# One set of column tiles for values and denominators in a decoder's second cross-attention

## The chip, the cores and the metric

The kernel runs on one core of one Trainium2 chip. The metric is the device time in microseconds (us) of one execution, as the median of several runs. A core has a matrix engine (TensorE, PE in the rows; its weight loads are listed as PEld), a vector engine (VectorE, DVE), a scalar engine (ScalarE, ACT), a general engine (GpSimd, POOL) and a queue for transfers (SyncE, SP). The engines run their own instruction lists and wait for one another at semaphores. TensorE writes to PSUM, whose banks hold 512 values of 32 bits in each of 128 partitions.

## The reference, cut to what matters

The whole is a decoder of two layers on 16 sequences of 100 tokens with 128 features. The change is in the second layer's cross-attention, from 100 tokens to a context of 1444 positions, with 16 heads of 8 features:

```python
q = jnp.einsum('btf,hfd->bhtd', x_to, Wq) + bq[None, :, None, :]
k = jnp.einsum('bsf,hfd->bhsd', x_from, Wk) + bk[None, :, None, :]
v = jnp.einsum('bsf,hfd->bhsd', x_from, Wv) + bv[None, :, None, :]
scores = jnp.einsum('bhtd,bhsd->bhts', q, k) / jnp.sqrt(jnp.float32(DH))
attn = jax.nn.softmax(scores, axis=-1)
out = jnp.einsum('bhts,bhsd->bhtd', attn, v)
concat = jnp.transpose(out, (0, 2, 1, 3)).reshape(out.shape[0], out.shape[2], H * DH)
return concat @ Wo.T + bo
```

## The kernel before

`cross_attention_1` works on one batch (one sequence) at a time. The context is cut into 12 chunks of 120 or 121 positions and the heads into two halves of eight, so a batch has 24 steps: step `s` is chunk `s % 12` of half `s // 12`. The loop over batches 1 to 14 is a loop on the chip with two batches in its body; batch 0 and batch 15 are written out. While batch `b` is weighed, the next one is prepared and the last one is finished, both in small units that a table, `plan`, deals to the steps. Each engine walks through the same steps in its own order.

One step on TensorE: `score(b, u, s)` (L1641) makes the scores of eight heads, two matmuls of 400 columns (four heads by 100 tokens), positions on the partitions, into a ring of three banks. ScalarE takes the exponential of each (L1722) into `p`. `weigh` comes two steps behind (`LAG`): `p` against the values (L1655) into `pvb`, and `p` against a block of ones (L1659) into `denb`, which gives the denominators. Each of these is a column tile, 32 columns of the array wide, that serves four heads: it multiplies all four heads' weights by all four heads' values, so a quarter of the result is of use. Two tiles for values and two for ones fill the 128 columns; the two matmuls of values and the two of ones have 400 columns each. A matmul of 32-bit values is listed as two records, called passes here, and `score`'s matmuls as one.

When the 12 chunks of a half are summed, `take_half` (L1821) on VectorE picks the heads' own parts from `pvb` and `denb` by a mask. `own_sums` and `finish` (L1829 to L1839) then add the masked parts, take the reciprocal, multiply, and add the bias of the values, features on the partitions; unit TAIL multiplies by the output weights (L1615) and adds to `x` (L1800).

The units that prepare the next batch run through three banks `aux`, unit `i` in bank `i % 3`; TensorE waits for a bank until VectorE has taken what was there three units before. Units 0 to 2 are the keys (L1601; taken by ScalarE, L1700, and VectorE, L1782), unit 3 the queries (L1605, and L1607 for `qT`; taken at L1789 and L1790), 4 to 6 the values, four chunks each (L1611, taken at L1796), 8 to 46 the 39 maxima (L1623, a matmul of 480 or 484 columns, and a reduction on VectorE, L1805), 47 the transpose of the negated maxima (L1627). In `plan` the maxima stand in steps 5 to 19, three or two in a step. In a step TensorE does all units but the last two, then `score`, a unit, `weigh`, a unit. After step 2's exponentials ScalarE also copies the queries (`qparts`, L1707) and the keys (`narrow`, L1713). The negated maxima go to a row of `qstack` by a transfer (L1568), for which the next batch's first scores wait.

Of the kernel before, what the change touches and what calls it, by code (L numbers as in the profile page):

```python
# [5 lines left out]
ALU = mybir.AluOpType  # L6
# [1447 lines left out]
def cross_attention_1(nc, k, ctxT_d, x, xT, ahead):  # L1454
# [10 lines left out]
    LAG = 2  # L1465
    TILES = -(-HEADS * L // D)
    THIRDS = [(off(0), off(4)), (off(4), off(8)), (off(8), S)]
    with Net(nc) as n:
# [5 lines left out]
        v = [n.sb(f"c1_v{u}", [SP_MAX, CH, D]) for u in range(2)]  # L1474
# [10 lines left out]
        own = n.sb("c1_own", [D, 4, L])  # L1485
        own_den = n.sb("c1_own_den", [D, 4, L])
        rden = n.sb("c1_rden", [D, L])
        cat = n.sb("c1_cat", [D, L])
        ring = n.ps("c1_ring", SLOTS)
        pvb = n.ps("c1_pvb", 1)  # L1490
        denb = n.ps("c1_denb", 1)
# [20 lines left out]
        s_cat = n.sem("c1_s_cat")  # L1512
        s_one = n.sem("c1_s_one")
        s_ones = n.sem("c1_s_ones")

        UNITS, TAIL, MAXIMA, TURN = 48, 7, 8, 47

        def unit(b, i):  # L1520
# [13 lines left out]
        first_plan = [i for i in range(UNITS) if i != TAIL]  # L1534
# [54 lines left out]
        def _(pe):  # L1589
            def do(b, u, i):  # L1590
# [37 lines left out]
                t.then_inc(s_unit, twice(b, i))  # L1628
# [16 lines left out]
            def weigh(b, u, s):  # L1645
# [6 lines left out]
                st, sp_ = c == 0, c == CH - 1  # L1652
# [32 lines left out]
            pe.wait_ge(s_ones, 2)  # L1685
# [3 lines left out]
            do(B, 0, TAIL)  # L1689

        @block.scalar
        def _(act):
# [10 lines left out]
            def keep_high_queries(b):  # L1703
                act.wait_ge(s_ufree, unit(b, 3) + 1)
# [32 lines left out]
        def _(pool):  # L1737
            def stack_queries(b, u):

                pool.wait_ge(s_ufree, unit(b, 3) + 1)  # L1740
# [23 lines left out]

            set_ones(0)
# [3 lines left out]
            set_ones(1)  # L1769
            batches(pool, batch)  # L1770

        @block.vector
        def _(dve):
            def take(b, u, i):
# [10 lines left out]
                elif i == 3:  # L1785
                    if not (isinstance(b, int) and b == -1):
                        dve.wait_ge(s_q16, j)
                        dve.wait_ge(s_qlow, j)
                    dve.tensor_scalar(qT[:, :], bank[:, 4 * L:5 * L], k["bq2"][:, 0:1], HD1 ** -0.5, ALU.add, ALU.mult)  # L1789
# [3 lines left out]
                elif i < TAIL:  # L1793
                    c = 4 * (i - 4)
# [3 lines left out]
                elif i == TAIL:  # L1798
# [278 lines left out]
```

## Time and profile before

| | us |
|---|---|
| median of 3 runs | 2927.8 |
| lowest and highest run | 2924.2 and 2929.75 |
| span of the profiled execution, first to last instruction | 2923.1 |
| share of the span in which PE, DVE, ACT, POOL are busy | 92%, 67%, 45%, 36% |

The profiled execution's time outside its span is not listed; the median of the runs is 4.7 us above the span. Busy shares are means over many stages. The second cross-attention lies between about 1908 and 2706 us of the span.

### The profile page before, as it was taken

Reading aid. Unit: us, or ns where it says so; the run is one execution under the profiler, and the core shown is the slowest. Engines: PE = TensorE matmul, PEld = TensorE weight load, DVE = VectorE, ACT = ScalarE, POOL = GpSimd, SP = SyncE. Lnnn points to the kernel's source line nnn. Section 1 sums busy time; section 2 is a strip of 40 time slices with the busy share of each in tenths; the row PEclk is TensorE's granted clock in tenths of the full one; section 3 lists DMA queues with packets and bytes.
Section 4 is the critical chain, followed back from the end, with each engine's and each line's share of the span. In section 5 each row is a group of like instructions: output and inputs, shape, how many; then the busy total and the mean of one; then the engine's idle time right before and its main releaser. Section 6 shows DMA issues by size and latency. Waiting matters only on the chain. (4 is left out here: it accounts for less than half of the span.)

```text
span 2923.1 us, 43119 instructions
## 1 busy us (share of the span) xinstructions
PE 2679.4 (92%) x13308; PEld 1774.7 (61%) x13308; DVE 1957.4 (67%) x3296; ACT 1325.7 (45%) x2183; POOL 1049.1 (36%) x639
## 2 busy tenths in 40 slices
PE   7869999999999999999999688679999999999797
PEld 6747776777777777777777466433434444443575
DVE  4576776766667766677766689777767676764312
ACT  0045444554445544455444255225555555555443
POOL 0025555545555455554555467130101011110211
PEclk6589999999999999999999799779999999999798
DMA  2020000000000000000000000052323232220000
GB/s 88 0 85 1 21 21 22 21 2 21 21 22 21 2 21 21 22 21 2 21 11 1 0 1 0 1 150 52 72 51 71 51 71 56 66 53 19 1 0 11
DMA packets 24540, 87.13 MB, mean 30 GB/s; under 512 B 8336, under 2 KB 10708, under 8 KB 23652
## 3 DMA queue, kind: packets, MB, share of 16 engines
q1 hardware_dynamic: 23932, 84.91, 11.2%
q8 instruction: 86, 1.41, 0.2%
q14 instruction: 90, 0.74, 0.1%
q10 hardware_dynamic: 432, 0.07, 0.0%
HBM read 48.55 MB, written 0.82 MB: 17 GB/s over the span
## 5 line engine op out<-in xcount | busy, mean ns | idle before, releaser
L795 POOL TENSOR_TENSOR acc<-acc,p 120x800 f32<-120x800 f32 (+1 forms) x320 | 607.9, 1900 | 583.4 <-ACT p L733 578.6
L647 PE MATMUL pvb<-p,ctxN 120*128 120x400 f32 (+1 forms) x1536 | 584.6, 502 | 12.7 <-issue 11.3
L862 DVE TENSOR_TENSOR p<-ring,krs 120x800 f32<-120x800 f32 (+1 forms) x384 | 379.3, 988 | 226.9 <-PE ring L637 216.6
L1722 ACT ACTIVATE c_p<-c_ring 120x400 f32<-120x400 f32 (+1 forms) x768 | 344.6, 500 | 348.1 <-PE c_ring L1641 348.1
L712 ACT ACTIVATE sq<-knb 121x512 f32<-121x512 f32 (+1 forms) x372 | 222.3, 598 | 587.0 <-PE knb L570 322.4
L733 ACT ACTIVATE p<-p,bias 120x800 f32<-120x800 f32 (+1 forms) x384 | 367.8, 958 | 151.3 <-DVE p L862 150.9
L1805 DVE TENSOR_REDUCE c_mx<-c_aux 128x1 f32<-128x480 f32 (+3 forms) x624 | 376.4, 653 | 59.2 <-PE c_aux L1623 46.4
L647 PEld LDWEIGHTS pvb<-p,ctxN 120*128 120x128 f32 (+1 forms) x1536 | 288.9, 190 | 160.4 <-issue 15.7
L635 PE MATMUL ring<-qp_high,ctx_high 128*120 128x400 f32 (+1 forms) x768 | 348.7, 454 | 6.0 <-DVE p L862 5.1
L1655 PE MATMUL c_pvb<-c_p,c_v 120*32 120x400 f32 (+1 forms) x1536 | 332.2, 511 | 0.0
L1659 PE MATMUL c_denb<-c_p,ones 120*32 120x400 f32 (+1 forms) x1536 | 332.2, 511 | 0.0
L637 PE MATMUL ring<-qp_high,ctx_low 128*120 128x400 f32 (+1 forms) x768 | 265.6, 346 | 0.0
L636 PE MATMUL ring<-qp_low,ctx_high 128*120 128x400 f32 (+1 forms) x768 | 265.5, 346 | 0.0
L1743 POOL TENSOR_TENSOR c_q<-head_of,c_qT 128x1600 bf16<-128x1600 f32 x16 | 45.8, 2864 | 597.4 <-DVE c_qall L1790 597.4
L1641 PE MATMUL c_ring<-c_qstack,c_kstack 97*120 97x400 f32 (+1 forms) x768 | 257.3, 416 | 2.8 <-DMA c_qstack<-c_neg 2.6
L807 DVE TENSOR_REDUCE kss<-sq 120x8 f32<-120x512 f32 (+1 forms) x384 | 246.9, 663 | 4.5 <-ACT sq L712 4.1
L1623 PE MATMUL c_aux<-c_k,c_q 128*128 128x480 bf16 (+3 forms) x624 | 220.7, 387 | 6.5 <-DVE c_mx L1805 4.8
L568 PE MATMUL knb<-wk_high,ctx_high 128*121 128x512 f32 (+1 forms) x372 | 180.4, 485 | 19.0 <-DMA ctxN<-in_ctxN 10.4
L1641 PEld LDWEIGHTS c_ring<-c_qstack,c_kstack 97*120 97x120 f32 (+1 forms) x768 | 127.7, 185 | 104.4 <-ACT c_p L1722 75.9
L1623 PEld LDWEIGHTS c_aux<-c_k,c_q 128*128 128x128 bf16 (+1 forms) x624 | 51.4, 98 | 214.6 <-DVE c_mx L1805 172.2
L886 DVE RECIPROCAL rden<-rden 128x200 f32<-128x200 f32 x128 | 177.9, 1392 | 0.0
L635 PEld LDWEIGHTS ring<-qp_high,ctx_high 128*120 128x120 f32 (+1 forms) x768 | 140.9, 183 | 47.5 <-issue 10.9
(248 smaller groups left out, 4294.7 us busy)
## 6 DMA issues: line engine op xcount, KB each, us to landing
c_kstack<-c_khigh SPq DMA_DIRECT2D x128, 180.5 KB, 3.9
ctx_in<-in_ctxT SPq DMA_DIRECT2D x16, 722.0 KB, 4.2
c_ctxT<-in_ctxT SPq DMA_DIRECT2D x16, 722.0 KB, 4.1
c_kstack<-c_klow SPq DMA_DIRECT2D x64, 180.5 KB, 3.8
ctxN<-in_ctxN SPq DMA_DIRECT2D x16, 720.0 KB
w_up<-in_w_up SPq DMA_DIRECT2D x2, 2048.0 KB
w_down<-in_w_down SPq DMA_DIRECT2D x1, 2048.0 KB
w_down<-in_w_down SPq DMA_DIRECT2D x1, 1024.0 KB
```

What stands on the lines that cost most here:

```text
L635: pe.matmul(dst, ctx_high[u][:, at], qp_high[u][:, heads], start=True, stop=False)
L637: t = pe.matmul(dst, ctx_low[u][:, at], qp_high[u][:, heads], start=False, stop=True)
L647: t = pe.matmul(pvb[:, a, 0:4 * L], ctxN[u][0:rows(c), c, :], p[s % 4][0:rows(c), a * 4 * L:(a + 1) * 4 * L], start=(c == 0), stop=(c == C ...
L733: act.activation(p[s % 4][0:r, :], p[s % 4][0:r, :], ACT.Exp, bias=bias[u][0:r, c:c + 1]).then_inc(s_exp, 1)
L795: pool.tensor_tensor(acc[half][0:r, :], acc[half][0:r, :], p[s % 4][0:r, :], ALU.add).then_inc(s_acc, 1)
L862: dve.tensor_tensor(p[s % 4][0:r, :].rearrange("p (a h l) -> p a h l", a=2, h=4), ring[0:r, 2 * (i % 2):2 * (i % 2) + 2, 0:4 * L].rearrang ...
L1623: t = pe.matmul(aux[0:m, bank, 0:hi - lo], q16[:, t_ * D:t_ * D + m], k16[:, lo:hi], start=True, stop=True)
L1641: t = pe.matmul(ring[0:r, i % SLOTS, 0:4 * L], kstack[u][0:STACK + 1, g, off(c):off(c) + r], qstack[u][:, 4 * g * L:4 * (g + 1) * L], star ...
L1655: pe.matmul(pvb[32 * g:32 * g + 32, 0, 0:4 * L], v[u][0:r, c, 32 * g:32 * g + 32], p[s % 4][0:r, a * 4 * L:(a + 1) * 4 * L], start=st, sto ...
L1659: t = pe.matmul(denb[32 * q:32 * q + 32, 0, 0:4 * L], k["ones"][0:r, 0:32], p[s % 4][0:r, a * 4 * L:(a + 1) * 4 * L], start=st, stop=sp_)
L1722: act.activation(p[s % 4][0:r, a * 4 * L:(a + 1) * 4 * L], ring[0:r, (2 * s + a) % SLOTS, 0:4 * L], ACT.Exp).then_inc(s_exp, 1)
L1805: dve.tensor_reduce(mx[0:m, t_, part:part + 1], bank[0:m, 0:hi - lo], AX_X, ALU.max).then_inc(s_ufree, 1)
```

## The change

The values of a head get a ninth column of ones and seven of zeros, so a head takes 16 columns and two heads one column tile of 32. A tile then sums values and denominators of its two heads together, over 200 columns (two heads by 100 tokens); four such tiles serve the eight heads of a half, and the tiles against the block of ones go. Each half has a bank of its own. `take_half` copies 128 x 200 sums to SBUF as they are. Dividing is done with tokens on the partitions: unit TURN_SUMS transposes the four blocks of sums, VectorE takes the reciprocals and multiplies the own parts into `cat`, unit TURN_CAT transposes `cat`, VectorE copies it, and unit OUT multiplies by the output weights. The bias of the values is added when the values are taken from `aux`. `qT` becomes a unit of its own. The maxima stand in steps 6 to 19. GpSimd writes the zeros and ones once, before batch 0.

```diff
-        v = [n.sb(f"c1_v{u}", [SP_MAX, CH, D]) for u in range(2)]
+        v = [n.sb(f"c1_v{u}", [SP_MAX, CH, HEADS, VW]) for u in range(2)]
...
-        pvb = n.ps("c1_pvb", 1)
-        denb = n.ps("c1_denb", 1)
+        pvb = n.ps("c1_pvb", 2)
...
-        plan = {0: [0], 1: [1], 2: [2, 3], 3: [4, 5], 4: [6], 5: [TAIL], 21: [TURN]}
-        FIRST, AFTER = 5, 20
+        plan = {0: [0], 1: [1], 2: [2, 3], 3: [4, 5], 4: [6, TURN_SUMS], 5: [LAST_V, TURN_CAT], 6: [OUT], 21: [TURN]}
+        FIRST, AFTER = 6, 20
...
-                    sp.wait_ge(s_unit, unit(b - 1, TAIL))
+                    sp.wait_ge(s_unit, unit(b - 1, LAST_V) + 1)
                     load(b + 2, u)
...
-                    t = pe.matmul(aux[:, bank, 4 * L:5 * L], k["wq2"][:, :], tokens, start=True, stop=True)
+                elif i == QT:
+                    t = pe.matmul(aux[:, bank, 0:L], k["wq2"][:, :], xT[:, bass.ds((b + 1) * L, L)],
                                   start=True, stop=True)
...
-                elif i == TAIL:
-                    pe.wait_ge(s_cat, b)
-                    t = pe.matmul(aux[0:L, bank, 0:D], cat[:, :], k["wo2T"][:, :], start=True, stop=True)
+                elif i == TURN_SUMS:
+                    pe.wait_ge(s_take, 2 * b)
+                    for j in range(4):
+                        t = pe.transpose(aux[0:L, bank, j * D:(j + 1) * D],
+                                         pvs[:, j // 2, (j % 2) * L:(j % 2 + 1) * L], k["ident"][:, :])
+                elif i == TURN_CAT:
+                    pe.wait_ge(s_ufree, unit(b, TURN_SUMS) + 1)
+                    t = pe.transpose(aux[:, bank, 0:L], cat[:, :], k["ident"][0:L, 0:L])
+                elif i == OUT:
+                    pe.wait_ge(s_ufree, unit(b, TURN_CAT) + 1)
+                    t = pe.matmul(aux[0:L, bank, 0:D], catT[:, :], k["wo2T"][:, :], start=True, stop=True)
...
-                for a in range(2):
-                    g = 2 * half + a
-                    pe.matmul(pvb[32 * g:32 * g + 32, 0, 0:4 * L], v[u][0:r, c, 32 * g:32 * g + 32],
-                              p[s % 4][0:r, a * 4 * L:(a + 1) * 4 * L], start=st, stop=sp_)
-                for a in range(2):
-                    q = (2 * half + a + 2) % 4
-                    t = pe.matmul(denb[32 * q:32 * q + 32, 0, 0:4 * L], k["ones"][0:r, 0:32],
-                                  p[s % 4][0:r, a * 4 * L:(a + 1) * 4 * L], start=st, stop=sp_)
+                for q in range(4):
+                    h = 8 * half + 2 * q
+                    t = pe.matmul(pvb[32 * q:32 * q + 32, half, 0:2 * L],
+                                  v[u][0:r, c, h:h + 2, :].rearrange("p h e -> p (h e)"),
+                                  p[s % 4][0:r, q * 2 * L:(q + 1) * 2 * L], start=(c == 0), stop=(c == CH - 1))
...
+            def pad_values(u):
+
+                pool.wait_ge(s_ones, u + 2)
+                pool.memset(v[u][:, :, :, HD1:VW], 0.0).then_inc(s_pad, 1)
+                pool.wait_ge(s_pad, u + 1)
+                pool.memset(v[u][:, :, :, HD1:HD1 + 1], 1.0).then_inc(s_ones, 1)
...
-                    dve.tensor_copy(v[u][0:r, c:c + 4, :].rearrange("p c d -> p (c d)"), bank[0:r, :])\
-                       .then_inc(s_ufree, twice(b, i))
+                    dve.tensor_tensor(v[u][0:r, c:c + 4, :, 0:HD1],
+                                      bank[0:r, :].rearrange("p (c h d) -> p c h d", c=4, h=HEADS),
+                                      bv_rows[0:r, :].rearrange("p (h d) -> p h d", h=HEADS).unsqueeze(1)
+                                      .to_broadcast([r, 4, HEADS, HD1]), ALU.add).then_inc(s_ufree, counts(b, i))
+                elif i == TURN_SUMS:
+                    sums = bank[0:L, :].rearrange("l (a y q e) -> l a y q e", a=2, y=2, q=4)
+                    parts = cat[:, :].rearrange("l (a q y d) -> l a q y d", a=2, q=4, y=2)
+                    for y in range(2):
+                        dve.reciprocal(rden[:, y, :, :], sums[:, :, y, :, VW * y + HD1]).then_inc(s_fin, 1)
+                    for y in range(2):
+                        dve.wait_ge(s_fin, 2 * (b - 1) + y + 1)
+                        t = dve.tensor_tensor(parts[:, :, :, y, :], sums[:, :, y, :, VW * y:VW * y + HD1],
+                                              rden[:, y, :, :].unsqueeze(3).to_broadcast([L, 2, 4, HD1]), ALU.mult)
...
+                elif i == TURN_CAT:
+                    dve.tensor_copy(catT[:, :], bank[:, 0:L]).then_inc(s_ufree, 1)
...
-                lo = 64 * half
-                for dst, src, at in ((own, pvb, lo), (own_den, denb, 64 - lo)):
-                    dve.wait_ge(s_pv, NS * b + CH * (half + 1))
-                    t = dve.tensor_tensor(dst[lo:lo + 64, :, :],
-                                          src[at:at + 64, 0, 0:4 * L].rearrange("p (j l) -> p j l", j=4),
-                                          over_heads(k["head_in_four"][at:at + 64, :], L), ALU.mult)
-                t.then_inc(s_take, 1)
...
+                dve.wait_ge(s_pv, NS * b + CH * (half + 1))
+                dve.tensor_copy(pvs[:, half, :], pvb[:, half, 0:2 * L]).then_inc(s_take, 1)
```

`own_sums` and `finish` are removed with their calls.

## Rows read from the trace of the kernel before

**Rows 1.** Windows: us, busy of PE, PEld, DVE, ACT, POOL, granted clock, DMA.

```profile
1927.30:1937.40 10.10, 10.10 (x19) 1.87 (x18) 10.10 (x19) 0.00 (x0) 4.38 (x1) 0.50 0.98 337
...
1949.30:2666.78 717.48, 704.89 (x4816) 297.72 (x4819) 519.01 (x877) 374.90 (x795) 107.63 (x90) 1.00 0.26 61
...
2187.86:2235.74 47.88, 47.00 (x323) 19.82 (x322) 34.92 (x59) 25.00 (x54) 7.18 (x6) 1.00 0.26 58
2201.75:2230.26 28.51, 28.28 (x194) 10.56 (x196) 24.66 (x42) 13.57 (x31) 1.43 (x2) 1.00 0.15 31
```

**Rows 2.** Who waited for whom, 1950 to 2700 us: total, times, longest.

```profile
ACT c_p L1722 <- PE c_ring L1641: 321.1, 366, 2.7
```

**Rows 3.** Timeline of PE in a step without units: start, duration.

```profile
2232.34 0.62 PE L1641 MATMUL c_ring<-c_qstack,c_kstack 97*120 97x400 f32 x2
2232.89 0.53 PE L1655 MATMUL c_pvb<-c_p,c_v 120*32 120x400 f32 x2
2232.91 0.53 PE L1659 MATMUL c_denb<-c_p,ones 120*32 120x400 f32 x2
2233.25 0.51 PE L1655 MATMUL c_pvb<-c_p,c_v 120*32 120x400 f32 x2
...
2233.70 0.63 PE L1641 MATMUL c_ring<-c_qstack,c_kstack 97*120 97x400 f32 x2
```

**Rows 4.** Timeline of ACT: steps 2 to 7, then 20, 0 and 1.

```profile
2192.20 0.90 ACT L1722 ACTIVATE c_p<-c_ring 121x400 f32<-121x400 f32 x2 [0.70 <-PE c_ring L1641]
...
2195.74 0.54 ACT L1707 ACTIVATE c_qparts<-c_qall 96x400 fp32r<-96x400 f32 x1 [2.06 <-DVE c_qall L1790]
...
2197.47 0.87 ACT L1722 ACTIVATE c_p<-c_ring 121x400 f32<-121x400 f32 x2
2198.67 0.90 ACT L1722 ACTIVATE c_p<-c_ring 120x400 f32<-120x400 f32 x2 [0.33 <-PE c_ring L1641]
2202.05 0.90 ACT L1722 ACTIVATE c_p<-c_ring 120x400 f32<-120x400 f32 x2 [2.48 <-PE c_ring L1641]
2203.96 0.90 ACT L1722 ACTIVATE c_p<-c_ring 120x400 f32<-120x400 f32 x2 [1.02 <-PE c_ring L1641]
2205.67 0.90 ACT L1722 ACTIVATE c_p<-c_ring 120x400 f32<-120x400 f32 x2 [0.81 <-PE c_ring L1641]
...
2230.16 0.90 ACT L1722 ACTIVATE c_p<-c_ring 120x400 f32<-120x400 f32 x2 [1.11 <-PE c_ring L1641]
...
2235.73 0.90 ACT L1722 ACTIVATE c_p<-c_ring 121x400 f32<-121x400 f32 x2 [0.47 <-PE c_ring L1641]
...
2237.91 0.90 ACT L1722 ACTIVATE c_p<-c_ring 121x400 f32<-121x400 f32 x2 [0.70 <-PE c_ring L1641]
```

**Rows 5.** Timeline of DVE: the first batch's maxima, and within a batch.

```profile
1922.74 22.16 DVE L1805 TENSOR_REDUCE c_mx<-c_aux 128x1 f32<-128x484 f32 x39 [1.33 <-PE c_aux L1623]
...
2193.70 0.72 DVE L1782 SCALAR_TENSOR_TENSOR c_klow<-c_aux,bk,c_khigh 128x480 fp32r<-128x480 f32 x1 [0.26 <-ACT c_khigh L1700]
...
2195.14 0.56 DVE L1790 SCALAR_TENSOR_TENSOR c_qall<-c_aux,c_qbias 96x400 f32<-96x400 f32 x1
...
2219.81 5.41 DVE L1805 TENSOR_REDUCE c_mx<-c_aux 128x1 f32<-128x484 f32 x9
```

**Rows 6.** Timeline of PE: transposes, first scores, queries, values, output.

```profile
125.81 3.63 PE L295 MATMUL hid_turned<-ident,hidden 128*100 128x128 f32 x16 [0.74 <-PEq L54]
...
1948.27 0.99 PE L1641 MATMUL c_ring<-c_qstack,c_kstack 97*121 97x400 f32 x2 [2.63 <-DMA c_qstack<-c_neg]
...
2193.71 0.93 PE L1605 MATMUL c_aux<-xT,wq_thrice 128*96 x8
...
2198.47 1.04 PE L1611 MATMUL c_aux<-wv,c_ctxT 128*120 128x128 f32 x8
...
2200.96 0.43 PE L1615 MATMUL c_aux<-wo2T,c_cat 128*100 128x128 f32 x2 [0.64 <-DVE c_cat L1839]
```

**Rows 7.** Groups by form: count, busy us, mean ns, idle before.

```profile
L831 DVE COPY qblk<-qb 64x400 f32<-64x400 f32 x32 | 18.1, 567 | 23.5 <-PE qb L589 22.1
...
L1444 DVE TENSOR_TENSOR la_o<-la_banks,la_rnrm 100x128 f32<-100x128 f32 x16 | 3.7, 285 | 0.2
```

More of the change, by code:

```diff
@@ L1484, in cross_attention_1 @@
         p = [n.sb(f"c1_p{j}", [SP_MAX, HALF]) for j in range(4)]
[L1485 to L1488, printed above, removed]
+        pvs = n.sb("c1_pvs", [D, 2, 2 * L])
+        rden = n.sb("c1_rden", [L, 2, 2, 4])
+        cat = n.sb("c1_cat", [L, D])
+        catT = n.sb("c1_catT", [D, L])
         ring = n.ps("c1_ring", SLOTS)
-        pvb = n.ps("c1_pvb", 1)
-        denb = n.ps("c1_denb", 1)
+        pvb = n.ps("c1_pvb", 2)
         aux = n.ps("c1_aux", SLOTS)
@@ L1511, in cross_attention_1, with counts @@
         s_fin = n.sem("c1_s_fin")
-        s_cat = n.sem("c1_s_cat")
         s_one = n.sem("c1_s_one")
         s_ones = n.sem("c1_s_ones")
-        UNITS, TAIL, MAXIMA, TURN = 48, 7, 8, 47
+        s_pad = n.sem("c1_s_pad")
+        s_half = n.sem("c1_s_half")
+        UNITS, MAXIMA, TURN = 51, 11, 50
+        QALL, QT, LAST_V = 3, 4, 8
+        VALUES = {5: 0, 6: 1, 8: 2}
+        TURN_SUMS, TURN_CAT, OUT = 7, 9, 10
+        TAIL = [TURN_SUMS, TURN_CAT, OUT]
         def unit(b, i):
             if isinstance(b, int) and b >= B - 1:
-                return UNITS * B + b - (B - 1)
+                return UNITS * B + len(TAIL) * (b - (B - 1)) + TAIL.index(i)
             return UNITS * (b + 1) + i
-        def twice(b, i):
-            return 2 if isinstance(b, int) and b <= 0 and i == TAIL - 1 else 1
-        plan = {0: [0], 1: [1], 2: [2, 3], 3: [4, 5], 4: [6], 5: [TAIL], 21: [TURN]}
-        FIRST, AFTER = 5, 20
+        def counts(b, i):
+            if not (isinstance(b, int) and b <= 0):
+                return 1
+            return {TURN_SUMS - 1: 2, LAST_V: 3}.get(i, 1)
+        plan = {0: [0], 1: [1], 2: [2, 3], 3: [4, 5], 4: [6, TURN_SUMS], 5: [LAST_V, TURN_CAT], 6: [OUT], 21: [TURN]}
+        FIRST, AFTER = 6, 20
         for i in range(3 * TILES):
             plan.setdefault(FIRST + i * (AFTER - FIRST) // (3 * TILES), []).append(MAXIMA + i)
-        first_plan = [i for i in range(UNITS) if i != TAIL]
+        first_plan = [i for i in range(UNITS) if i not in TAIL]
         block = n.ctx.enter_context(nc.Block())
@@ L1547, in planned @@
             for i in plan.get(s, []):
-                if tail if i == TAIL else prep:
+                if tail if i in TAIL else prep:
                     yield i
@@ L1688, in _ @@
                 weigh(B - 1, 1, s)
-            do(B, 0, TAIL)
+            for i in TAIL:
+                do(B, 0, i)
         @block.scalar
@@ L1792, in take @@
                                              op1=ALU.add).then_inc(s_ufree, 1)
-                elif i < TAIL:
-                    c = 4 * (i - 4)
-                    r = rows(c)
-                    dve.tensor_copy(v[u][0:r, c:c + 4, :].rearrange("p c d -> p (c d)"), bank[0:r, :])\
-                       .then_inc(s_ufree, twice(b, i))
-                elif i == TAIL:
+                elif i == QT:
+                    if not (isinstance(b, int) and b == -1):
+                        dve.wait_ge(s_q16, j)
+                    dve.tensor_scalar(qT[:, :], bank[:, 0:L], k["bq2"][:, 0:1], HD1 ** -0.5, ALU.add,
+                                      ALU.mult).then_inc(s_ufree, 1)
+                elif i in VALUES:
+                    c = 4 * VALUES[i]
+                    r = rows(c)
+                    dve.tensor_tensor(v[u][0:r, c:c + 4, :, 0:HD1],
[11 more added lines that the diff above has]
+                                              rden[:, y, :, :].unsqueeze(3).to_broadcast([L, 2, 4, HD1]), ALU.mult)
+                        if y:
+                            t.then_inc(s_ufree, 1)
+                        else:
+                            t.then_inc(s_half, 1)
+                elif i == TURN_CAT:
+                    dve.tensor_copy(catT[:, :], bank[:, 0:L]).then_inc(s_ufree, 1)
+                elif i == OUT:
                     xb = x[:, bass.ds(b - 1, 1), :].rearrange("l b d -> l (b d)")
@@ L1844, in batch @@
                         take_half(b - 1, 1)
-                    if s == 3 and tail:
-                        own_sums(b - 1)
-                    if s == 4 and tail:
-                        finish(b - 1)
                     if s == CH + LAG:
@@ L1862, in _ @@
             take_half(B - 1, 1)
-            own_sums(B - 1)
-            finish(B - 1)
-            take(B, 0, TAIL)
+            for i in TAIL:
+                take(B, 0, i)
 def decoder(nc, a, out):
@@ L1896, in decoder @@
             k[name] = load(name, [D, 1])
-        for name in ("bq1", "bk2", "bq2", "bv2"):
+        for name in ("bq1", "bk2", "bq2"):
             k[name] = load(name, [D, 1])
@@ L1901, in decoder @@
         k["rank_row"] = row("rank_row", E)
+        bv_rows = load("bv2_rows", [SP_MAX, D], a["bv2"].rearrange("d o -> (d o)").partition_broadcast(SP_MAX))
         k["pick"] = load("pick", [D, E])
```

44 lines of the change are left out of this document (17 added, 27 removed).

## The prediction

> **What bounds it now.** I read first the windows of busy time and clock over the second cross-attention, then the chain of waits there, and then one batch on PE, ACT and DVE in the timeline. Fifteen batches, from the first exponential of batch 0 to the first of batch 15, take 717.48 us, and one in the middle 47.88 us; the granted clock is 1.00 (2.4 GHz) throughout [rows 1]. In that batch PE is busy 47.00 of 47.88 us, DVE 34.92, ACT 25.00 [rows 1], and the longest true wait is ACT's for scores: 321.1 us in 366 times [rows 2]. (POOL's longer waits for a batch's queries are idle time of an engine with little to do.) So PE sets the pace, but not with equal margin everywhere. I cut the batch at the exponentials (I call the pair of step s exp(s)) [rows 4]:
>
> - exp(2) to exp(3): 5.27 us. After exp(2) ACT is held by the key copies and waits 2.06 us for DVE's `qall` (L1790).
> - exp(3) to exp(4): 1.20 us. Nothing else is in the way here, so this is the loop score, exponential, next score by itself: score(s+1) needs exp(s)'s first half.
> - exp(4) to the first maximum on DVE: 3.08 us, to 2201.75, where the fourth window begins [rows 1, 4].
> - The 39 maxima, first start to last end: 28.51 us, DVE busy 24.66 of them [rows 1]. Steps with three maxima take 1.91 us and with two 1.71 [rows 4]: they differ by one matmul of PE, not by a reduction of DVE, so PE sets them.
> - Last maximum (2230.26) to exp(0): 5.47 us, four steps of 1.39 us on average.
> - exp(0) to exp(2): 4.35 us, of which the first step is 2.18 [rows 4].
>
> The sum is 47.88.
>
> **What one step of `weigh` costs.** In a step without other units the scores start at 2232.34, the four tiles' first passes together at 2232.89 to 2232.91, the second ones at 2233.25, and the next scores at 2233.70 [rows 3]. So scores take 0.55 us of PE and `weigh` 0.81: two passes of 0.36 and about 0.09 to leave. The four tiles run at once, two of them in the same PSUM bank. After the change there are again four tiles in two passes, over 200 columns for 400. 400 columns at two cycles each would be 0.333 us at 2.4 GHz, which leaves 0.03 of the 0.36 as overhead; a pass over 200 should take 0.19 to 0.20 and `weigh` 0.46 (from 0.81). Bounds: nothing gained, if a pass were bound by its issue or weight loads, and 0.40, if the whole 0.81 halved. I take 0.35 saved, since the starts in the rows are 0.01 us apart and so not what a pass waits for.
>
> **Step by step.** Times are relative to the batch in the rows.
>
> 1. exp(2) to exp(3). `weigh` ends 0.35 sooner and `wq2`'s two matmuls have become their own unit, so the eight `wq2_thrice` matmuls (0.93 us from 2193.71 [rows 6]) end near 2194.3. DVE reaches `qall` when `klow` is done at 2194.42; before it began at 2195.14, after the `qT` operation that is now behind it [rows 5]. The chain through `qparts` and `narrow` to exp(3) moves by 0.72: 4.55.
> 2. exp(3) to exp(4): 1.20 as before. The queries, a `weigh` and the first values fit on PE ahead of it, as exp(3) is set by ACT.
> 3. exp(4) to the first maximum. Score(4) starts 0.66 before exp(4); 0.46 later the eight value matmuls start and hold PE 0.97 (1.04 with their drain [rows 6]), then `weigh` 0.46, then the four transposes of TURN_SUMS. Sixteen like them, one record each, took 3.63 us [rows 6], 0.23 each, and bound the four at 0.9; a record of the value matmuls over as many columns takes 0.97 / 8 = 0.12. I take 0.11 each, near the latter, as this loop runs at full clock: 0.45. Score(5) so starts 1.7 after exp(4). Then values again and `weigh` to 3.55, where TURN_CAT starts. DVE has by then done the reciprocals and the two products: a product of 100x128 with broadcast heads takes 0.285 [rows 7], here it is 64 columns; I take 0.75 for the four with their waits. What is late is the copy to `catT`: DVE is busy with the last values until about 3.95 (0.7 for 512 columns, by the 0.567 of a copy of 400 [rows 7]), copies 0.25, and PE waits some 0.5 us at OUT. Behind that wait on PE stand the first maximum, score(6) and so exp(6). OUT starts at 4.2; before, output matmul (2200.96 [rows 6]) to first maximum (2201.75) was 0.8, so the first maximum comes 5.03 after exp(4), 1.95 later than now. This is the price of dividing token-major: two more handovers between PE and DVE.
> 4. The 39 maxima. PE's steps become 1.56 and 1.36 us; the plan now has 14 steps, eleven with three and three with two: 21.2 us. DVE needs for 39 maxima back to back 22.16 us, as the preparation of the first batch shows, where nothing else runs; and in the loop nine came in 5.41 us while PE scored and weighed beside them [rows 5]. To that comes one half's copy: 200 columns lie between 0.285 (128 columns) and 0.567 (400) [rows 7]; I take 0.36. DVE: 22.5. The two are so near each other that I add 0.3: 22.8. DVE becomes the bound here, and 0.35 saved in 14 steps is not what is gained but 5.7.
> 5. Last maximum to exp(0). With DVE the bound, PE stands at a full ring of three banks and issues the last maximum three reductions of 0.57 before the end, less the handover: 1.64; exp(20) falls 0.75 before the end of the last maximum, exp(21) 0.45 behind it, exp(22) to exp(0) at the 1.20 of the loop: 4.05. The row of negated maxima must land before score(0): PE sat 2.63 us between the end of that transpose and the first score behind the DMA [rows 6]; here 2.8 lie between them, so it is just hidden.
> 6. exp(0) to exp(2): PE sets both steps, 0.35 less each, and the second has a little slack: 3.6.
>
> Sum: 4.55 + 1.20 + 5.03 + 22.8 + 4.05 + 3.6 = 41.2, against 47.88: 6.65 saved, 14 times: 93. Batch 0 has no tail, so none of step 3's transposes and wait: 47.2 becomes 39.8, 7.4 saved. Batch 15 has no preparation: 23 steps go from 1.37 to 1.20, 3.9, less 0.3 for the tail's transposes. The preparation loses 0.3 by the split unit. What follows the last `weigh` I count at nothing (some 2 us may be won).
>
> Nothing is counted for: the value products for copies (one DVE pass each, off the path but for the one in step 3); POOL's four memsets, which run while DVE does the first 39 maxima (PE waits for these before it starts a batch; DVE was busy with them without a gap although POOL worked 4.38 us of that window [rows 1]); the row load of `bv2`, one more among the loads of the recurrence; twice the width of `v`; the removed sums and divisions on DVE, 6 us a batch, of which only step 1, half a copy in step 4 and the wait before OUT are on the path. SP's load of the next context waits for the last values, as now, and is needed a batch later.
>
> All: 93 + 7.4 + 3.6 - 0.3 = 103.7 off the span of 2923.1: 2819.4, and with the 4.7 us by which the median of the runs, 2927.8, exceeds that span, 2824.
>
> **Rivals.**
>
> *The reductions do not run back to back.* For: in the loop DVE is busy 24.66 of 28.51 us [rows 1], the nine in a row are its longest run. If the maxima take 25 us, 2.2 more in 15 batches, it is 2857. Against: those nine ran at 0.57 each with scores and weights between their matmuls [rows 5], and scores and `weigh` are now 1.0 us together, less than two reductions.
>
> *The tiles do not get twice as cheap.* If a pass keeps a floor by issue or weight loads, PE stays the bound. With one of the two passes unchanged `weigh` is 0.64, the steps 1.74 and 1.54, the maxima 24.0, and steps 1, 3 and 6 lose 0.7: 1.9 a batch more, 2852. With 0.81 unchanged, nothing is left but DVE's shorter work against the new transposes: about 2915. Against it: the four starts of a pass lie within 0.02 us of each other [rows 3], so neither issue nor weight loads hold them apart there. The Trainium skill (TensorE: Matmul & The Clock Gate, "Wait — 56ns, not 53.3ns?") tells of a floor of about 62 ns per matmul where the sequencer decodes in microcode. By it eight matmuls would start over 0.43 us, `weigh` would take about 0.7, and I estimate the sum at 2865, where the rows give 2824. The trace speaks against it within a burst, with starts 0.01 us apart [rows 3]; how a longer run of short matmuls goes no row shows.
>
> *The handovers cost more.* Each of TURN_SUMS, TURN_CAT and OUT has PE wait for DVE. If the four small DVE operations take 1.5 us more than I say, PE waits at TURN_CAT too and the batch loses 1.5 to 2: 2850.
>
> *Slower: the clock falls in the maxima.* PE now waits for DVE in each of these steps. In the preparation, where PE does only the maxima at DVE's pace, the clock is 0.50 [rows 1]. At 1.2 GHz a three-maxima step would need about 2.9 us of PE, the 14 steps 39 us, 16 more a batch: 3050. It decides from about 40% of that stretch on at half clock. Against: PE keeps scores and weights there, 21.2 of 22.8 us, and in the batches, each with 0.88 us without a matmul, the clock stayed at 1.00 [rows 1]. The Trainium skill (the same page, "A second HAM failure mode: psum-queue depth-cycling") tells of a kernel that cycled PSUM banks, whose short idles let the clock swing although each matmul looked fast. By that rule the time would be toward 3050; the trace of before, with the same three banks, shows no swing.
>
> **How the numbers follow.** Forecast 0.50, with a range of its own of 2810 to 2838 (the 0.3 and 0.5 us of steps 3 and 4 either way); reductions slower 0.15; handovers 0.13; tiles not halved 0.12; clock 0.05; better than 2806, if step 3 has no wait and the end wins its 2 us, 0.05. Left out below 2806 and above 2866 are about 2 in 10. Faster by over 0.2% (5.9 us, about what a measurement of this kernel can tell from no change): 0.93; same 0.02, tiles unchanged and the handovers dearer; slower 0.05, the clock.
>
> **What would show it.** `weigh` at 0.46 from start to next scores; steps of 1.20 where there are no units; 39 maxima in under 23.5 us with DVE's idle gone and PE's weight loads waiting for DVE; exp(3) 4.55 behind exp(2); a wait of about 0.5 us on PE before OUT; batch period 41.2; clock 1.00. Wrong would be a period over 44, a pass still near 0.36, or a clock under 1 in the batches.

## The result, and the profile after

The changed kernel takes 2835.26 us (median of 4 runs, 2830.91 to 2837.0) against 2926.0 of the kernel before on the same chip (4 runs): a ratio of 0.9694, with 95% between 0.9676 and 0.9713. The forecast was 2824, with a range of 2806 to 2866. The time lies in the range, and in the narrower one of 2810 to 2838 near its upper end; 11 us of the gain forecast did not come. The profiled execution took 2833.85 us with a span of 2831.9, which is 91.2 under the span before, where the working had 103.7.

First the windows of the kernel after: the fifteen batches of the loop, one batch in the middle, its 39 maxima. They answer to [rows 1]; columns as there.

```profile
1950.15:2579.95 629.80, 606.98 (x4886) 311.29 (x4889) 440.45 (x848) 374.84 (x796) 107.77 (x90) 1.00 0.30 69
2160.19:2202.14 41.95, 40.46 (x328) 20.79 (x327) 29.46 (x57) 24.99 (x54) 7.19 (x6) 1.00 0.29 67
2174.58:2197.36 22.78, 22.78 (x186) 10.40 (x186) 22.60 (x41) 12.67 (x29) 0.00 (x0) 1.00 0.14 28
```

The loop went from 717.48 to 629.80 us and the batch from 47.88 to 41.95. In the maxima DVE is now busy 22.60 of 22.78 us, where it was 24.66 of 28.51: it has become the bound of this stretch. PE shows busy all the time and yet waits, which only the chain of waits in the same stretch shows (total, times, longest):

```profile
PEld c_aux L1641 <- DVE c_mx L1849: 6.7, 27, 0.3
```

The clock is 1.00 in all three windows. ACT in the same batch answers to [rows 4]; the pairs below are exp(2), the queries' narrowing, exp(3) to exp(6), and exp(20) to exp(0) of the next batch.

```profile
2163.88 0.90 ACT L1737 ACTIVATE c_p<-c_ring 121x400 f32<-121x400 f32 x2 [0.37 <-PE c_ring L1659]
...
2166.62 0.54 ACT L1722 ACTIVATE c_qparts<-c_qall 96x400 fp32r<-96x400 f32 x1 [1.28 <-DVE c_qall L1812]
...
2168.36 0.87 ACT L1737 ACTIVATE c_p<-c_ring 121x400 f32<-121x400 f32 x2
2169.56 0.90 ACT L1737 ACTIVATE c_p<-c_ring 120x400 f32<-120x400 f32 x2 [0.33 <-PE c_ring L1659]
2171.85 0.90 ACT L1737 ACTIVATE c_p<-c_ring 120x400 f32<-120x400 f32 x2 [1.39 <-PE c_ring L1659]
2174.83 0.90 ACT L1737 ACTIVATE c_p<-c_ring 120x400 f32<-120x400 f32 x2 [2.08 <-PE c_ring L1659]
...
2197.26 0.90 ACT L1737 ACTIVATE c_p<-c_ring 120x400 f32<-120x400 f32 x2 [0.78 <-PE c_ring L1659]
2198.49 0.90 ACT L1737 ACTIVATE c_p<-c_ring 120x400 f32<-120x400 f32 x2 [0.32 <-PE c_ring L1659]
...
2202.14 0.90 ACT L1737 ACTIVATE c_p<-c_ring 121x400 f32<-121x400 f32 x2 [0.32 <-PE c_ring L1659]
```

DVE answers to [rows 5]: the queries, the last values, the copy that OUT waits for, and the maxima.

```profile
2166.02 0.57 DVE L1812 SCALAR_TENSOR_TENSOR c_qall<-c_aux,c_qbias 96x400 f32<-96x400 f32 x1
...
2172.73 0.69 DVE L1823 TENSOR_TENSOR c_v<-c_aux,bv_rows 120x512 f32<-120x512 f32 x1 [0.65 <-PE c_aux L1621]
2173.45 0.26 DVE L1841 COPY c_catT<-c_aux 128x100 f32<-128x100 f32 x1
...
2174.58 7.58 DVE L1849 TENSOR_REDUCE c_mx<-c_aux 128x1 f32<-128x484 f32 x13
...
2187.74 0.35 DVE L1863 COPY c_pvs<-c_pvb 128x200 f32<-128x200 f32 x1
2188.01 9.35 DVE L1849 TENSOR_REDUCE c_mx<-c_aux 128x1 f32<-128x480 f32 x16
```

And PE at the two places that decide the verdict: the output projection, and the last maxima. They answer to [rows 3, 6].

```profile
2173.10 0.31 PE L1630 MATMUL c_aux<-ident,c_cat 100*128 100x100 f32 x1
2173.76 0.46 PE L1633 MATMUL c_aux<-wo2T,c_catT 128*100 128x128 f32 x2 [0.35 <-DVE c_catT L1841]
...
2194.12 0.55 PE L1672 MATMUL c_pvb<-c_p,c_v 120*32 120x200 f32 x8
2194.60 0.39 PE L1641 MATMUL c_aux<-c_k,c_q 128*64 128x484 bf16 x1
2194.92 0.62 PE L1659 MATMUL c_ring<-c_qstack,c_kstack 97*120 97x400 f32 x2
2195.48 0.39 PE L1641 MATMUL c_aux<-c_k,c_q 128*64 128x480 bf16 x1
2195.80 0.55 PE L1672 MATMUL c_pvb<-c_p,c_v 120*32 120x200 f32 x8
2196.28 0.39 PE L1641 MATMUL c_aux<-c_k,c_q 128*64 128x480 bf16 x1
2196.60 0.63 PE L1659 MATMUL c_ring<-c_qstack,c_kstack 97*120 97x400 f32 x2
```

`weigh` holds PE from 2194.12 to the next matmul at 2194.60: 0.48 us, forecast 0.46. Cut at the same points as the prediction, the batch reads:

| part of the batch | before | forecast | after |
|---|---|---|---|
| 1. exp(2) to exp(3) | 5.27 | 4.55 | 4.48 |
| 2. exp(3) to exp(4) | 1.20 | 1.20 | 1.20 |
| 3. exp(4) to the first maximum | 3.08 | 5.03 | 5.02 |
| 4. the 39 maxima | 28.51 | 22.8 | 22.78 |
| 5. last maximum to exp(0) | 5.47 | 4.05 | 4.78 |
| 6. exp(0) to exp(2) | 4.35 | 3.6 | 3.69 |
| sum | 47.88 | 41.2 | 41.95 |

Five terms are within 0.1 us; the fifth is 0.73 longer than forecast. Over the program, the cuts at the first exponentials of batch 0, 1 and 15, at the last exponential and at the end give:

| stretch | forecast gain | measured gain |
|---|---|---|
| up to exp(0) of batch 0 | -0.3 | -0.85 |
| batch 0 | 7.4 | 4.78 (46.93 to 42.15) |
| 14 batches | 93 | 82.9 (47.90 to 41.97 on average) |
| batch 15, to its last exponential | 3.6 | 1.96 (31.63 to 29.67) |
| behind it | 0 | 2.48 (224.73 to 222.25) |
| sum | 103.7 | 91.3 |

The first row is smaller than what the same start-up varies by from one kernel to the next (exp(0) of batch 0 fell between 1944.72 and 1951.60 in the eleven profiles of this study). The second largest shortfall, batch 0, has the same fifth term in it (5.49 to 5.04), and two more: its exp(0) to exp(2) did not get shorter at all (4.45 to 4.44, ACT waits for the key matmuls there), and its first maximum came 2.04 us later behind exp(4) (1.93 to 3.97) although it has no transposes: by `plan` the first maxima move from step 5 to step 6, and the third value unit from step 4 to step 5, here too.

### The profile page after: what moved, and what is told of

It is laid out like the page before. It is cut to its first block and busy times, and to the rows that moved or that the text cites. A ratio compares the mean times of both kernels' runs of the same rounds, so it can differ in the third digit from the quotient of the medians.

```text
span 2831.9 us, 43328 instructions
## 1 busy us (share of the span) xinstructions
PE 2576.1 (91%) x13388; PEld 1790.0 (63%) x13388; DVE 1871.6 (66%) x3264; ACT 1325.4 (47%) x2183; POOL 1052.9 (37%) x643
## 5 line engine op out<-in xcount | busy, mean ns | idle before, releaser
L1849 DVE TENSOR_REDUCE c_mx<-c_aux 128x1 f32<-128x480 f32 (+3 forms) x624 | 358.2, 644 | 3.9 <-PE c_aux L1641 0.9
L1659 PE MATMUL c_ring<-c_qstack,c_kstack 97*120 97x400 f32 (+1 forms) x768 | 251.0, 408 | 23.7 <-ACT c_p L1737 16.1
L1672 PE MATMUL c_pvb<-c_p,c_v 120*32 120x200 f32 (+1 forms) x3072 | 210.3, 345 | 0.2 <-ACT c_p L1737 0.2
L1659 PEld LDWEIGHTS c_ring<-c_qstack,c_kstack 97*120 97x120 f32 (+1 forms) x768 | 120.9, 184 | 81.6 <-ACT c_p L1737 72.2
L636 PEld LDWEIGHTS ring<-qp_low,ctx_high 128*120 128x120 f32 (+1 forms) x768 | 141.5, 184 | 38.4 <-issue 35.4
L1641 PEld LDWEIGHTS c_aux<-c_k,c_q 128*128 128x128 bf16 (+1 forms) x624 | 59.2, 97 | 147.1 <-DVE c_mx L1849 118.6
```

The lines of the kernel that those rows point to most:

```text
L636: pe.matmul(dst, ctx_high[u][:, at], qp_low[u][:, heads], start=False, stop=False)
L1641: t = pe.matmul(aux[0:m, bank, 0:hi - lo], q16[:, t_ * D:t_ * D + m], k16[:, lo:hi], start=True, stop=True)
L1659: t = pe.matmul(ring[0:r, i % SLOTS, 0:4 * L], kstack[u][0:STACK + 1, g, off(c):off(c) + r], qstack[u][:, 4 * g * L:4 * (g + 1) * L], star ...
L1849: dve.tensor_reduce(mx[0:m, t_, part:part + 1], bank[0:m, 0:hi - lo], AX_X, ALU.max).then_inc(s_ufree, 1)
```

## Experiments

The theories. *Mine*: the gain is the halved pass, until DVE's reductions take over; what is missing in the fifth term was lost by PE, which does not stand a full ring ahead of DVE when the last maximum comes. *First rival*: the reductions are the whole bound and PE plays no part. *Second rival*: the gain is DVE's shorter work in the loop (no masks, sums and divisions), not PE's. In the tables below a batch is always the sixth, of the same place as above.

**e1: the narrow output undone.** The changed kernel with 400 columns in each pass, the moving operand read twice; everything else of the change stays.

```
-t = pe.matmul(pvb[32*q:32*q+32, half, 0:2*L], ..., p[s%4][0:r, q*2*L:(q+1)*2*L], ...)
+t = pe.matmul(pvb[32*q:32*q+32, half, 0:4*L], ...,
+              p[s%4][0:r, q*2*L:(q+1)*2*L].unsqueeze(1).to_broadcast([r, 2, 2*L]), ...)
```

> The kernel after, but each of the four tiles streams its 200 columns twice in one matmul of 400 columns (the second half lies beside the first and is not used); all else, VectorE's shorter work among it, stays. Theory (the gain is TensorE's halved passes): a pass takes 0.36 us again, weigh 0.81, TensorE is the bound again, the 39 maxima take 26 to 28 us, the batch 46 to 47.5, the kernel 2900 to 2920. Rival (the gain is VectorE's shorter masks, sums and division): the batch stays under 43 and the kernel under 2850.

Measured: 2930.46 us (10 runs), 1.0026 of before [1.0017, 1.0035]. It is no faster than before but a little slower; the expectation was 10 to 30 us too low. PE, and the windows of the batch and its maxima:

```profile
2232.63 0.88 PE L1672 MATMUL c_pvb<-c_p,c_v 120*32 120x400 f32 x8
2233.44 0.62 PE L1659 MATMUL c_ring<-c_qstack,c_kstack 97*120 97x400 f32 x2
```

```profile
2188.45:2236.83 48.38, 47.57 (x328) 20.48 (x327) 30.68 (x57) 25.06 (x54) 7.18 (x6) 1.00 0.25 56
2204.53:2231.35 26.82, 26.82 (x184) 10.10 (x186) 23.74 (x41) 12.71 (x29) 0.00 (x0) 1.00 0.08 16
```

`weigh` is back at 0.81 (2232.63 to 2233.44). So 200 columns less in two passes are 0.33 us, 0.165 a pass, and the number of tiles alone explains nothing. The batch is 0.50 longer than before: the fewer DVE passes and the calmer maxima (26.82 for 28.51) do not pay for the later first maximum (5.69 for 3.08). All of the gain, and 7.6 us more (1.0026), hangs on the halved pass. What that pass would give beside DVE's old work, no run tested.

**e4: DVE's relief alone.** The kernel before, with the masks, the two sums, the reciprocal, the division and the bias replaced by one copy for each half and one for the result, so that DVE has nearly as little to do as after the change while PE keeps its 400 columns. It leaves out the denominators, the sums and the bias.

```
-for dst, src, at in ((own, pvb, lo), (own_den, denb, 64 - lo)): ... tensor_tensor(..., ALU.mult)
+dve.tensor_copy(own[lo:lo+64, 0:2, :], pvb[lo:lo+64, 0, 0:2*L]...)
 ...
-(two reductions, reciprocal, product, bias)
+dve.tensor_copy(cat[:, :], own[:, 0, :])
```

> The kernel before, but with VectorE's masks, sums and division left out: a half is taken by one copy of 200 columns and the result by one copy (it leaves out the denominators, the sums over the masked parts and the bias of the values). TensorE's tiles stay at 400 columns. Theory (VectorE's work there is off the path but for the take in step 14 and the wait ahead of the output): 0.4 and 0.7 us a batch, the kernel 2906 to 2914. Rival (VectorE's shorter work is most of the gain): 2865 or less.

Measured: 2904.57 us (4 runs), 0.9939 [0.9924, 0.9954].

```profile
2182.08:2228.83 46.75, 46.74 (x323) 19.85 (x322) 30.17 (x53) 24.99 (x53) 7.17 (x6) 1.00 0.26 58
```

1.1 us a batch came, as expected (the kernel lies 1.4 us under the range given), against 5.9 by the change. DVE's busy time fell from 34.92 to 30.17, below which the changed kernel lies by only 0.7, and the period hardly followed: the second rival falls.

**e3: reductions over half their columns.** The changed kernel, each maximum taken over half of its positions.

```
-dve.tensor_reduce(mx[...], bank[0:m, 0:hi - lo], AX_X, ALU.max)
+dve.tensor_reduce(mx[...], bank[0:m, 0:(hi - lo) // 2], AX_X, ALU.max)
```

> The kernel after, but each reduction looks at only half of the columns of a maximum (it leaves out half of the positions), so VectorE takes about 0.4 us for one instead of 0.65. Theory (VectorE is the bound in the maxima, TensorE only 1.0 to 1.4 us behind it): the maxima of a batch fall from 22.8 to 21.4 to 21.8 us, the batch to about 40.8, the preparation loses 6 to 8 us, the kernel comes to about 2811. First rival (TensorE is the bound already): only the preparation gains, 2828. Second rival (VectorE is the bound by far): up to 9.8 us a batch, below 2740.

Measured: 2820.39 us (4 runs), 0.9646 [0.9631, 0.9661]; the batch 41.32. The window of its maxima, and who waited there:

```profile
2169.59:2191.47 21.88, 21.88 (x180) 9.95 (x178) 15.14 (x41) 12.61 (x28) 0.00 (x0) 1.00 0.14 30
```

```profile
DVE c_mx L1849 <- PE c_aux L1641: 6.1, 17, 0.5
...
PEld c_aux L1641 <- DVE c_mx L1849: 0.6, 2, 0.3
```

The kernel lies between the theory and the first rival. The wait changed sides: DVE waits for PE, and the maxima still take 21.88 of 22.78 us. DVE bounds them, and PE is only 0.9 us behind. So neither theory has it whole: with DVE out of the way, maxima and end together take 21.88 + 5.05 = 26.93 us, which is still more than the 22.8 + 4.05 = 26.85 that the forecast had for a kernel bound by DVE. PE itself was mis-costed. Where, the steps show: they are 1.58 and 1.38 us, near the 1.56 and 1.36 of the forecast, except for the last two before exp(20), 1.58 and 1.67 where two maxima cost 1.38 elsewhere. The preparation, from its first reduction to exp(0) of batch 0, became 4.1 us shorter and not 6 to 8 (22.44 for 26.56): its reductions took 12.37 us for 22.15, but the first scores then waited 8.4 us, by the profile for the row of negated maxima, where it was 2.6.

**e2: a full last tile.** The 1600 rows of queries are 12.5 tiles of 128, so the last three maxima are matmuls with 64 columns of weights. In this kernel the queries are filled with zeros to 13 whole tiles.

```
-q16 = n.sb("c1_q16", [D, HEADS * L], BF16)
+q16 = n.sb("c1_q16", [D, TILES * D], BF16)     # filled once: pool.memset(q16[:, HEADS*L:], 0.0)
-m = min(D, HEADS * L - t_ * D)
+m = D
```

> The kernel after, but the 13th tile of queries is filled with zeros to 128 columns, so its three maxima's matmuls are as wide as the others. Theory (the 0.7 us a batch that the forecast missed between the last maximum and the next batch is TensorE stopping around the three 64-column matmuls): scores start 0.03 us behind a maximum there too, the last maximum is issued earlier, exp(20) comes about 0.5 before the end of the last reduction instead of 0.1, the batch takes 41.2 to 41.5, the kernel 2824 to 2830. Rival (TensorE is late there only because the last step has two maxima): no change, 2835.

Measured: 2826.57 us (5 runs), 0.9672 [0.9658, 0.9685], about 9 us below the changed kernel by its median, 6.4 by the ratios, and within the theory's 2824 to 2830. The batch is 41.47. PE at the same place:

```profile
2191.17 0.55 PE L1675 MATMUL c_pvb<-c_p,c_v 120*32 120x200 f32 x8
2191.66 0.38 PE L1644 MATMUL c_aux<-c_k,c_q 128*128 128x484 bf16 x1
2191.70 0.71 PE L1662 MATMUL c_ring<-c_qstack,c_kstack 97*120 97x400 f32 x2
2192.24 0.38 PE L1644 MATMUL c_aux<-c_k,c_q 128*128 128x480 bf16 x1
2192.55 0.55 PE L1675 MATMUL c_pvb<-c_p,c_v 120*32 120x200 f32 x8
```

Behind a maximum with 128 columns of weights the scores start 0.04 us later (2191.66 to 2191.70); behind one with 64 they start 0.32 later (2194.60 to 2194.92 and 2196.28 to 2196.60 above). From a maximum's start over the scores to the next matmul are 0.58 us here (2191.66 to 2192.24) and 0.88 there (2194.60 to 2195.48): the matmul that is half as wide costs PE up to 0.3 us more where scores follow. Where `weigh` follows, it costs nothing (0.31 here, 2192.24 to 2192.55, and 0.32 there, 2195.48 to 2195.80). The last two steps fell from 1.57 and 1.68 to 1.38 each, the maxima from 22.78 to 22.57 and the end from 4.78 to 4.50. That is 0.48 a batch, of which 0.28 lies in the fifth term, and 0.45 of its 0.73 stays. The Trainium skill (TensorEngine Tiling (Array Packing), "Tiling Modes", Key Properties) says that going from one tiling mode to another drains TensorE, whereas another tile of the same mode does not. The rows fit this, with 0.32 against 0.04 us, though the trace shows the columns of the weights and names no mode.

**e8: the full tile in the kernel before.** The same edit as e2, without the change.

> The kernel before, with the 13th tile filled to 128 columns alone. Theory (the stops around the three 64-column matmuls are TensorE's time, whichever kernel): steps 18 and 19 become 1.7 like the others (they were 1.91 and 2.01), 0.5 to 0.7 us a batch, the kernel 7 to 11 us below before. Rival (that time appears only where VectorE is the bound): no change.

Measured: 2915.37 us (10 runs), 0.9975 of before [0.9966, 0.9985], 7.5 us less, as the theory had it. Steps 18 to 20 on ACT:

```profile
2219.11 0.90 ACT L1725 ACTIVATE c_p<-c_ring 120x400 f32<-120x400 f32 x2 [1.00 <-PE c_ring L1644]
2220.81 0.90 ACT L1725 ACTIVATE c_p<-c_ring 120x400 f32<-120x400 f32 x2 [0.80 <-PE c_ring L1644]
2222.51 0.90 ACT L1725 ACTIVATE c_p<-c_ring 120x400 f32<-120x400 f32 x2 [0.80 <-PE c_ring L1644]
```

The steps are 1.70 and 1.70; before they were 1.91 and 2.00. So the stop was in the kernel before as well, and its exp(20) at 2230.16, 0.10 ahead of the end of the maxima [rows 1, 4], carried it, unread.

**e5: the last values ahead of the transposes.** Step 3 put the wait at OUT down to DVE, busy with the last values; their unit also stands between the two transposes on PE. Here it moves one step forward, the second values' unit goes ahead of score(4), where PE waits 0.79 us for the exponential, and TURN_CAT comes behind `weigh` of its step.

```
-VALUES = {5: 0, 6: 1, 8: 2};  TURN_SUMS = 7
+VALUES = {5: 0, 6: 1, 7: 2};  TURN_SUMS = 8
-plan = {..., 4: [6, TURN_SUMS], 5: [LAST_V, TURN_CAT], 6: [OUT], ...}
+plan = {..., 4: [6, LAST_V, TURN_SUMS], 5: [TURN_CAT], 6: [OUT], ...}
```

> The kernel after, with the second values' unit ahead of score(4), where TensorE waits 0.8 us for the exponential, the third values' unit behind score(4), TURN_SUMS behind that weigh, and TURN_CAT behind weigh in step 5. Theory (the path from exp(4) to the first maximum is TensorE's own work plus the wait before OUT): one values' unit of 0.97 us leaves that path, the wait before OUT stays at about 0.5 us; the first maximum comes about 0.8 us sooner, the batch takes 41.1 to 41.3, the kernel is 10 to 13 us faster than after, 2822 to 2825 by the runs of its first measurement. Rival (what the path loses there comes back in the maxima, where TensorE is nearly the bound): less than 4 us gained.

Measured: 2820.71 us (5 runs), 0.9654 [0.9637, 0.967]; the batch 41.07, and exp(4) to the first maximum 4.14 instead of 5.02. That is a little better than expected.

```profile
2169.31 0.55 PE L1672 MATMUL c_pvb<-c_p,c_v 121*32 121x200 f32 x8
2169.79 0.30 PE L1630 MATMUL c_aux<-ident,c_cat 100*128 100x100 f32 x1
2170.45 0.46 PE L1633 MATMUL c_aux<-wo2T,c_catT 128*100 128x128 f32 x2 [0.35 <-DVE c_catT L1843]
```

The other parts of the batch stayed within 0.02 us. The wait at OUT kept its 0.35, although DVE is free when TURN_CAT ends: it is the way from PE to DVE and back (transpose, copy of 0.26, output), not DVE's values, that PE waits for.

**e6: scores into that wait.** e5, and the scores of step 6 ahead of OUT.

> The kernel of the values moved early, and in step 6 score(6) stands ahead of OUT, so that TensorE has work while catT is copied. Theory (the wait before OUT is exposed, 0.5 us a batch): the batch takes 40.6 to 40.9, the kernel 5 to 8 us less than with the values moved alone. Rival (the first maximum sets the stretch and comes no sooner, as OUT still waits for catT): less than 3 us.

Measured: 2816.88 us (5 runs), 0.9636 [0.962, 0.9652]; the batch 40.96.

```profile
2169.32 0.30 PE L1630 MATMUL c_aux<-ident,c_cat 100*128 100x100 f32 x1
2169.50 0.63 PE L1659 MATMUL c_ring<-c_qstack,c_kstack 97*120 97x400 f32 x2
2169.98 0.46 PE L1633 MATMUL c_aux<-wo2T,c_catT 128*100 128x128 f32 x2
```

The wait is gone (OUT 0.66 behind the start of TURN_CAT as before, with the scores in between), exp(6) comes 0.9 earlier, and yet only 0.1 a batch is left of it: the first maximum is no earlier (4.16 for 4.14), and DVE bounds from there on. That is 1.5 us in 14 batches, 3.8 by the medians of the runs: a result nearer the rival's (less than 3) than the theory's (5 to 8).

**e7: all of it.** e6 with the full tile of e2, and with ACT's two waits in batches 0 and 15 written in the other order.

> Values early, score(6) ahead of OUT, the 13th tile filled to 128 columns, and in batches 0 and 15 ScalarE waits for the scores first and for the buffer second, so that the score's semaphore no longer costs an instruction of its own. By the theory the parts add: 0.5 us a batch from the tile, 0.8 and 0.4 from the order, and steps of 1.22 instead of 1.28 in batch 15: batch 40.1 to 40.5, the kernel 24 to 30 us below after, about 2808. Rival (they share one slack): no better than the best part by more than 5 us.

Measured: 2812.23 us (5 runs), 0.9618 [0.9601, 0.9635], 23 us below the changed kernel by the medians; the batch 40.44. The parts add, 0.48, 0.88 and 0.11 to 1.47 of the 1.51 us a batch, though the kernel stays just short of the 24 to 30 expected; the rival falls. ACT in batch 15, first of the changed kernel, then of e7:

```profile
2600.65 0.90 ACT L1737 ACTIVATE c_p<-c_ring 120x400 f32<-120x400 f32 x2 [0.39 <-PE c_ring L1659]
2601.93 0.90 ACT L1737 ACTIVATE c_p<-c_ring 120x400 f32<-120x400 f32 x2 [0.38 <-PE c_ring L1659]
```

```profile
2581.17 0.90 ACT L1750 ACTIVATE c_p<-c_ring 120x400 f32<-120x400 f32 x2 [0.32 <-PE c_ring L1662]
2582.38 0.90 ACT L1750 ACTIVATE c_p<-c_ring 120x400 f32<-120x400 f32 x2 [0.32 <-PE c_ring L1662]
```

The step is 1.28 in the first and 1.22 in the second, as in the loop. The order of the waits did that: in e2, e5 and e6, without it, batch 15 still takes 29.6 to 29.7 us to its last exponential, in e7 28.5.

**e9: the maxima over fifteen steps.** e7 with the maxima spread over one step more, which gives each step of PE less to do.

```
-FIRST, AFTER = 6, 20
+FIRST, AFTER = 6, 21
```

> All changes of e7, and the maxima spread over steps 6 to 20 instead of 6 to 19. Theory (VectorE and TensorE are within 3% of each other in the maxima, and TensorE idles about 0.2 us in each of the four steps behind them): the stretch keeps its 22.5 us as VectorE's work is the same, and only three steps of 1.22 follow; but the row of negated maxima then lands 3.2 to 3.3 us behind the last maximum, so score(0) waits for it and of the 1.22 only 0.5 to 0.7 is won: batch 39.7 to 40.0, 7 to 10 us below e7. Rival (the row's transfer is later than that, or TensorE is the bound): within 3 us of e7 or slower.

Measured: 2808.3 us (5 runs), 0.9605 [0.9592, 0.9618]; the batch 40.20, the fastest of all. PE at the end of the maxima, and DVE there:

```profile
2188.73 0.27 PE L1648 MATMUL c_aux<-ident,c_negmx 128*13 128x128 f32 x1 [0.70 <-DVE c_negmx L1868]
```

```profile
2178.03 10.32 DVE L1864 TENSOR_REDUCE c_mx<-c_aux 128x1 f32<-128x484 f32 x18
2188.39 0.20 DVE L1868 TENSOR_REDUCE c_negmx<-c_mx 128x13 f32<-128x39 f32 x1
```

Exp(0) now comes 4.16 behind the last maximum (4.50 in e7), but the maxima take 22.52 (22.42), and the batch won 0.24 and not the 0.4 to 0.7 expected. The kernel is 3.9 us below e7 by the medians, between the 7 to 10 of the theory and the 3 of the rival. The negated row's transfer is not the reason, as PE waits for it only once, ahead of batch 0 (2.6 us). The transpose of the negated maxima stands ahead of `weigh` in step 21, and PE waits 0.70 us there for the negated maxima, which DVE has only just made. Whether the transpose placed one step later would give that back was not tried.

## Why the prediction came out as it did

- **What bounds, and where the gain is.** Shown. Without the halved pass nothing is gained (e1: 2930.46), and DVE's relief on its own gives little (e4: 18 us). `weigh` 0.48 for 0.46.
- **Steps 1, 2 and 6** (4.55, 1.20, 3.6): measured 4.48, 1.20, 3.69.
- **Step 3**, the price of the token-major division: 5.02 for 5.03, the term with the most parts in it. One part was misread: the wait at OUT, 0.35 for 0.5, was put down to DVE being busy with the last values. e5 takes the values away and the wait stays. What the values did cost is time on PE and DVE ahead of TURN_CAT, 0.88 us.
- **Step 4**: the maxima are DVE's, 22.78 for 22.8, in two runs of 23 (the first 13 in 7.58 us) and 16 (9.35) without a gap in the timeline, with a half's copy between them. The size is in part luck: the forecast added 0.3 to DVE's 22.5 because PE is near, and 0.2 of that is the 64-column tile, which it did not know of (22.57 in e2).
- **Step 5 failed.** It said that "PE stands at a full ring of three banks and issues the last maximum three reductions of 0.57 before the end", 1.64, so that exp(20) falls 0.75 before the end. The last maximum was issued 1.08 before the end (2196.28 to 2197.36), and exp(20) came 0.10 before it. The four steps behind it are 1.22 each for 1.20. Together 0.73 a batch, 10.2 us in 14 batches. Two things took the place of the full ring. The stops of the 64-column tile, shown by e2 and e8: without them exp(20) is 0.38 before the end, 0.28 of the 0.73, and the maxima are 0.2 shorter. And, argued from the steps of e2 and not tested by itself, PE's own pace: the last two steps hold two maxima each (from score to score), which take PE 1.38 and DVE 1.13, so its lead melts by 0.25 in each, from 1.64 to 1.14; in e2 the last maximum is issued 1.15 before the end. The stop was to be read in the trace of before: steps 18 and 19 there are 1.91 and 2.00 long where 1.71 was quoted for two maxima, and the second ended in a row that the prediction used for nothing but its start (2230.16 [rows 4]).
- **Batch 0** (7.4 forecast, 4.78 measured): the forecast started from 47.2 us, where the trace of before has 46.93. Its terms 1, 4, 5 and 6 sum to 8.6 and left 1.2 for the maxima's move by one step, which cost 2.04 (e7, with the third values earlier, still has 3.65 from exp(4) to the first maximum, for 1.93 before). Step 6's 0.75 did not come, since ACT waits for the key matmuls there, and the end came 0.45 earlier for 1.42.
- **Batch 15**: its steps fell to 1.28, not to the 1.20 of the loop, and e7 shows the reason: ACT's wait for the scores. What follows the last exponential, counted at nothing with "some 2 us may be won", gave 2.48: the output matmul starts 4.20 behind it, for 6.32 before. All these misses make 12.5 us on the span (2831.9 for 2819.4), and 11.3 on the median, which lies 3.4 above the profiled span and not 4.7. That difference of 1.3 and the 2.48 behind the last exponential fell the forecast's way by luck, outside its sum; without them the miss would be some 15 us.
- **The rivals.** Reductions with gaps: fell (22.60 busy of 22.78). Tiles not halved: fell (0.48). The Trainium skill's floor of about 62 ns a matmul where the sequencer decodes in microcode (TensorE: Matmul & The Clock Gate, "Wait — 56ns, not 53.3ns?") would have given a `weigh` of about 0.7. The eight records took 0.48 with the next matmul behind them, so that time did not come. Handovers dearer: fell (step 3). The clock: 1.00 in every window, with 27 waits of PE for DVE in the maxima.

## What to carry to other kernels

When a change hands the bound from one engine to the other, work out the last steps of the stretch for the new follower on its own: it is a full buffer ahead only if its steps there are shorter than those of the new bound. Read every step of the trace that differs from its neighbours before it goes into an average; two steps 0.2 and 0.3 us too long were there from the start and were worth some 7 us in either kernel. And ask of a step moved to a new place what it now stands in front of: one value unit between two transposes cost 0.88 us a batch (e5).

## What the runs showed of the hardware

- A matmul with 64 columns of weights among ones with 128 holds PE for up to 0.3 us: the scores start 0.32 behind it, 0.04 behind a full one (e2). Ahead of `weigh`, with its 32 columns, it makes no difference (0.32 and 0.31). Padding with zeros, more work, is faster, by 0.5 us a batch in both kernels (e2, e8).
- Column tiles of 32, four at once, with fp32 operands: `weigh` takes 0.48 us with 200 columns and 0.81 with 400 (e1). The difference is 0.165 us a pass for 200 columns, which is two cycles a column at 2.4 GHz, the clock granted there.
- ACT needs 0.06 us more from PE's scores to its exponential where the wait for scores stands as an instruction of its own, a semaphore instruction that the trace lists 0.06 us ahead of the exponential: 0.38 against 0.32 us (e7), 1.28 against 1.22 a step.
